# Tile 1's layer 0 in layer 1's second PSUM bank, and another order of the pair work and the gathers in step 2

## The chip, the cores and the metric

The kernel runs on one core of one Trainium2 chip. The metric is the device time of one execution in microseconds (us); the time shown is the median of three runs.

## The reference

512 samples have 32 embedding rows of 64 numbers each, gathered from 32 tables. Two layers of a compressed interaction network work on them, then a small three-layer MLP.

```python
def _cin_layer(h, x0, W, b):
    bsz, H, d = h.shape
    M = x0.shape[1]
    z = jnp.einsum('bhd,bmd->bhmd', h, x0).reshape(bsz, H * M, d)
    out = jnp.einsum('bcd,oc->bod', z, W) + b[None, :, None]
    return jax.nn.relu(out)
out0 = _cin_layer(inputs, inputs, W0, b0)      # 32 x 32 products -> 128 rows
next_hidden = out0[:, :half, :]                # 64 rows
direct0 = out0[:, half:, :]                    # 64 rows
direct1 = _cin_layer(next_hidden, inputs, W1, b1)   # 64 x 32 products -> 128 rows
result = jnp.concatenate([direct0, direct1], axis=1)
return jnp.sum(result, axis=-1)                # 192 numbers a sample
```

The 192 sums and 16 dense numbers then go through `relu(h @ W_top1 + b)`, `relu(h @ W_top2 + b)` and `@ W_top3`. Everything is float32.

## The kernel before

**Tiles and steps.** A tile is 8 samples: 8 x 64 = 512 columns. There are 64 tiles. A step i works on layer 0 of tile i and on layer 1 of tile i - 2 (`LAG`), so there are 66 steps; `steps` (L213) unrolls the first four, loops over groups of four, and unrolls the last. Each engine has its own program, written in the order in which it runs, and waits for the others by semaphores alone. An engine that waits holds everything behind it.

**Loads.** Pool gathers a tile's rows by indirect DMA into `emb` (two DMAs a tile, four tiles ahead, L354). SP stores them to `x_dram` and reads them back several times, so that the two factors of every product stand in the right partitions: `x4` and `s0` for layer 0 (`load0`), `s1` for layer 1 (`load1`), `x4p` and `z4p` for the pair product (`load_pair`, eight DMAs for two tiles). SP's order in step i is store(i+2), load0(i+1), load1(i-1), copies(i-1), and load_pair(i+1) in odd steps.

**Layer 0 of tile i.** ACT copies `x4` into the PSUM bank `f0` (`fixed0`, L404). DVE multiplies `s0` by it in two halves into `z0` (L618). PE multiplies by `w0x` (`pairs0`, four matmuls, L710) and adds one more product: for tiles 0 and 1 a small one of its own (`xn` by `w0n`, L717), for the others the pair product `z04` of two tiles at once (`rest0`, L720). The pair product is made in even steps: ACT copies `x4p` into `f0` (`fixed4`, L410), DVE multiplies it by `z4p` (`mult4`, L630), ACT copies the result to `z04` (L488), DVE subtracts to get the low part (`low0`, L633). All of layer 0 is summed in one PSUM bank, `out0`. ACT then reads it twice: `hidden` (L438) makes the 64 rows `hid`, `sums0` (L442) makes the 64 sums in eight instructions with an accumulator each. PE's `pairs0` of the next tile waits for both:

```python
if model > 0:
    pe.wait_ge(hid_done, i)
    pe.wait_ge(sum0_done, i)
```

**Layer 1 of tile t.** The 64 rows of `hid` are spread over 128 partitions, by SP's copies (`copies`, L306) and ACT's `fixed1` (L430) into the banks `f1`, or for tile 0 by two matmuls of PE with a selection matrix (`select1`, L775). DVE multiplies `s1` by `f1` in eight slots, in groups 0, (1, 2), 3, (4, 5), 7, 6 (`mult1`, L605). Slot 0 of even tiles is used as it is (L747, float32). Each other slot is split in a high and a low part: ACT makes the high part (`high`, L461 and L463), the low part is a subtraction, on Pool for slots 1, 2, 4, 5, 7 (L374) and on DVE for slots 3 and 6 (L578). PE multiplies each slot in two halves by three products (`split1`, L726, six matmuls a slot) and sums in one of the two banks of `out1`, by the parity of the tile (`acc1`). ACT reads them in `sums1` (L449) two steps later.

**Order in step 2** (`model == LAG`), the first step with layer 1. ACT: fixed4, hidden(1), sums0(1), the copy to `z04`, high of group 1, high of group 2, fixed0(3), high of groups 3 and 5. DVE: slot 0, mult4, slots 1 and 2, low0, slot 3, and so on. PE: pairs0(2), slot 0 of tile 0, rest0(2) with its wait for low0, then the split products. Pool: low parts of slots 1 and 2, the two gathers of tile 6, low parts of slots 4, 5, 7. In step 1 ACT does hidden(0), sums0(0), fixed0(2). PE's `select1` stands at the end of step 0.

Of the kernel before, what the change touches and what calls it, by code (L numbers as in the profile page):

```python
# [14 lines left out]
P = 128  # L15
# [24 lines left out]
def dlrm_tower(nc, dense, ids, offsets, table, Wt1, bt1, Wt2, bt2, Wt3, W0, b0, W1, b1, eye, out):  # L40
# [15 lines left out]
    with ExitStack() as ctx:  # L56
# [85 lines left out]
        def acc1(model):  # L142

            return out0[:, :] if model == TILES - 1 else out1[:, model % 2, :]

        def w_of(j):

# [198 lines left out]
        @block.gpsimd  # L346
        def _(pool):
            nc.gpsimd.memset(xn[:, :, :], 0.0).then_inc(xn_zero, 1)
            nc.gpsimd.memset(wtA[:, :], 0.0).then_inc(zeroed, 1)
            nc.gpsimd.memset(zA[:, :], 0.0).then_inc(zeroed, 1)  # L350
            pool.wait_ge(idx_ready, 1)

            def gather(indices, buf, j):
                pool.indirect_dma_start(  # L354
                    emb[:, buf, j, :], None, table,
                    bass.IndirectOffsetOnAxis(ap=indices.bitcast(U32), axis=0),
                ).then_inc(gathered[buf], 16)

            for t in range(UNROLL):
                for j in range(GJ):  # L360
                    gather(idx[:, t * GJ + j:t * GJ + j + 1], t, j)

            def body(i, model):
                if model + UNROLL < TILES:
                    buf = model % UNROLL
                    pool.wait_ge(stored[buf], landed(i, model, UNROLL, STORES))
                    nc.gpsimd.tensor_copy(idx_now[:, buf, :], idx[:, bass.ds((i + UNROLL) * GJ, GJ)]).then_inc(idx_copied, 1)
                    pool.wait_ge(idx_copied, i + 1)

                def low(k):  # L370
                    s = POOL_SLOTS[k]
                    g = [n for n in range(NG) if POOL_SLOTS[k] in GROUPS[POOL_GROUPS[n]][1]][0]
                    pool.wait_ge(hi_pool_done, NG * (i - LAG) + g + 1)
                    nc.gpsimd.tensor_tensor(z1_lo[:, s, :, :], z1[:, k, :, :], z1_hi[:, s, :, :].bitcast(F32),  # L374
                                            ALU.subtract).then_inc(lo_pool_done, 1)

                if model >= LAG:
                    low(0)
                    low(1)
                if model + UNROLL < TILES:  # L380
                    for j in range(GJ):
                        gather(idx_now[:, buf, j:j + 1], buf, j)
                if model >= LAG:
                    for k in range(2, NP - (model == STEPS - 1)):
                        low(k)

            steps(pool, body)

        @block.scalar
        def _(act):  # L390
# [41 lines left out]
            def hidden(t, model):  # L432
                act.wait_ge(prod0_done, 3 * t + 3)
                if model == 1:
                    act.wait_ge(f1_done, 1)
                elif model > 1:
                    act.wait_ge(hid4_in[(model - 1) % 2], spread(t - 1, model - 1))
                nc.scalar.activation(hid[:, :], out0[0:H, :], ACT.Relu, bias=b0_sb[0:H, :]).then_inc(hid_done, 1)  # L438

            def sums0(t):  # L440
                for r in range(TB):
                    done = nc.scalar.activation(junk[H:P, 0, r, :], out0[H:P, r * D:(r + 1) * D], ACT.Relu,  # L442
                                                bias=b0_sb[H:P, :], accum_out=zA[H:P, bass.ds(t * TB + r, 1)])
                done.then_inc(sum0_done, 1)

# [26 lines left out]
            def body(i, model):  # L472
                t, mt = i - LAG, model - LAG
                pair = model % 2 == 0
                if mt >= 1:
                    fixed1(t, mt)
                if LAG <= model < TILES and pair:
                    fixed4(i)
                if 1 <= model <= TILES:
                    hidden(i - 1, model - 1)  # L480
                if pair:
                    if 1 <= model <= TILES:
                        sums0(i - 1)
                    if LAG <= model < TILES:
                        act.wait_ge(mult4_done, i)
                        if model > LAG:
                            act.wait_ge(prod0_done, 3 * i)
                        nc.scalar.activation(z04[:, :], f0[:, :], ACT.Copy).then_inc(hi0_done, 2)  # L488
                if mt >= 1:
                    high(t - 1, mt - 1, 4)  # L490
                if not pair:
                    if mt >= 0:
                        high_first(t, mt)
                    if 1 <= model <= TILES:
                        sums0(i - 1)
                if mt >= 0:
                    high(t, mt, 1)
                    high(t, mt, 2)
                if mt >= 2 and pair:
                    sums1(t - 2, mt - 2)  # L500
                if model + 1 < TILES:
                    fixed0(i + 1, model + 1)
                if mt >= 2 and not pair:
                    sums1(t - 2, mt - 2)
                if mt >= 0:
                    high(t, mt, 3)
                    high(t, mt, 5)
# [27 lines left out]
        def _(dve):  # L535
# [72 lines left out]
            def body(i, model):  # L608
# [28 lines left out]
                dve.wait_ge(f1_done, t + 1)  # L637
                dve.wait_ge(s1_in[mt % 2][0], landed(t, mt, 2, S1S))
                mult1(t, mt, 0)
                if first_of_pair:  # L640
                    mult4()
                mult1(t, mt, 1)
                if first_of_pair:
                    low0()
                if mt % 2 == 1:
                    low_first(t)
# [3 lines left out]
                mult1(t, mt, 2)  # L650
                dve.wait_ge(s1_in[mt % 2][1], landed(t, mt, 2, S1S))
                mult1(t, mt, 3)
                low(t, 0)
                if model < STEPS - 1:
                    mult1(t, mt, 4)
                dve.wait_ge(lo_vec_done, NV * t + 1)
# [20 lines left out]
        def _(pe):  # L677
# [23 lines left out]
            def pairs0(i, model):  # L701
                if model == 0:
                    pe.wait_ge(w_hi_done, 2)
                if model > 0:
                    pe.wait_ge(hid_done, i)
                    pe.wait_ge(sum0_done, i)
                for k in range(2):
                    pe.wait_ge(mult0_done, 2 * i + k + 1)
                    for h in range(2):
                        last = nc.tensor.matmul(out0[:, :], w0x[:, 2 * k + h, :], z0[:, k, h, :],  # L710
                                                start=(k == 0 and h == 0), stop=False)
                    last.then_inc(prod0_done, 1)

            def rest0(i, model):
                if model < 2:
                    pe.wait_ge(multn_done, model + 1)
                    nc.tensor.matmul(out0[:, :], w0n[:, :], xn[:, model, :], start=False, stop=True).then_inc(prod0_done, 1)  # L717
# [12 lines left out]
            def first1(t, model):  # L730

                if model == 0:
                    pe.wait_ge(w_hi_done, 2 + C1 + NE)
                    pe.wait_ge(w_lo_done, C1)
                if model == TILES - 1:
                    pe.wait_ge(hid_done, TILES)
                    pe.wait_ge(sum0_done, TILES)
# [40 lines left out]
            def body(i, model):  # L778
# [3 lines left out]
                    first1(i - LAG, model - LAG)  # L782
                if model < TILES:
                    rest0(i, model)
                if model == 0:
                    select1()
                if model >= LAG:
                    split1(i - LAG, model - LAG)
# [53 lines left out]
```

## Time and profile before

| | |
|---|---|
| median of 3 runs | 1020.06 us (1019.53 to 1021.25) |
| the profiled execution | 1020.47 us, of it the span 1018.6 us |
| mean granted TensorE clock | 0.993 |
| busy: PE, DVE, ACT, POOL | 992.2, 969.6, 939.7, 893.7 us |
| weight loads (PEld) | 690.1 us |
| DMA | 282.98 MB, mean 278 GB/s |

The span is the time from the first to the last instruction of the profiled execution. PE is TensorE, DVE VectorE, ACT ScalarE, POOL GpSimd, SP SyncE; L605 is line 605 of the kernel. A granted clock of 1.00 is 2.4 GHz and 0.50 is 1.2 GHz. Idle time in brackets is the engine's own, with the instruction that ended it; names leave out buffer numbers, so `f` is `f0` or `f1`, `out` is `out0` or `out1`, and `z` one of several product tiles.

### The profile page before, as it was taken

Reading aid. Unit: us, or ns where it says so; the run is one execution under the profiler, and the core shown is the slowest. Engines: PE = TensorE matmul, PEld = TensorE weight load, DVE = VectorE, ACT = ScalarE, POOL = GpSimd, SP = SyncE. Lnnn points to the kernel's source line nnn. Section 1 sums busy time; section 2 is a strip of 40 time slices with the busy share of each in tenths; the row PEclk is TensorE's granted clock in tenths of the full one; section 3 lists DMA queues with packets and bytes.
Section 4 is the critical chain, followed back from the end, with each engine's and each line's share of the span. In section 5 each row is a group of like instructions: output and inputs, shape, how many; then the busy total and the mean of one; then the engine's idle time right before and its main releaser. Section 6 shows DMA issues by size and latency. Waiting matters only on the chain. (4 is left out here: it accounts for less than half of the span.)

```text
span 1018.6 us, 17141 instructions
## 1 busy us (share of the span) xinstructions
PE 992.2 (97%) x3665; PEld 690.1 (68%) x3665; DVE 969.6 (95%) x802; ACT 939.7 (92%) x2676; POOL 893.7 (88%) x514
## 2 busy tenths in 40 slices
PE   4799999999999999999999999999999999999998
PEld 2366676677667667667767766766766776776675
DVE  4799999999999999999999999999999999999984
ACT  2589999999999999999999999999999999999985
POOL 5289999999999999999999999999999999998781
PEclk8899999999999999999999999999999999999999
DMA  7978889888889888888987888888888898888530
GB/s 234 377 274 281 282 301 323 285 289 282 276 284 320 319 281 288 262 285 302 324 292 273 300 264 296 309 312 294 273 294 272 294 324 307 275 294 289 190 90 1
DMA packets 101107, 282.98 MB, mean 278 GB/s; under 512 B 16369, under 2 KB 33521, under 8 KB 84578
## 3 DMA queue, kind: packets, MB, share of 16 engines
q1 hardware_dynamic: 96034, 278.55, 78.9%
q0 software_dynamic: 4096, 4.20, 1.6%
q10 hardware_dynamic: 960, 0.03, 0.1%
q8 instruction: 6, 0.10, 0.0%
q14 instruction: 11, 0.09, 0.0%
HBM read 241.31 MB, written 8.39 MB: 245 GB/s over the span
## 5 line engine op out<-in xcount | busy, mean ns | idle before, releaser
L374 POOL TENSOR_TENSOR z_lo<-z,z_hi 128x1024 fp32r<-128x1024 f32 x319 | 759.8, 2407 | 71.4 <-ACT z_hi L461 60.8
L726 PE MATMUL out<-z_hi,w_hi 128*128 128x512 f32 x960 | 393.3, 410 | 2.6 <-POOL z_lo L374 2.3
L726 PE MATMUL out<-z_lo,w_hi 128*128 128x512 f32 x960 | 379.6, 395 | 0.0
L726 PE MATMUL out<-z_hi,w_lo 128*128 128x512 f32 x960 | 379.5, 395 | 0.0
L605 DVE TENSOR_TENSOR z<-s,f 128x2048 f32<-128x2048 f32 x191 | 368.2, 1928 | 1.0
L461 ACT ACTIVATE z_hi<-z 128x2048 fp32r<-128x2048 f32 x191 | 310.8, 1643 | 3.4 <-DVE z L605 1.9
L710 PE MATMUL out<-z,w0x 128*128 128x512 f32 x512 | 235.2, 603 | 11.0 <-issue 6.4
L726 PEld LDWEIGHTS out<-z_hi,w_hi 128*128 128x128 f32 x960 | 180.5, 188 | 61.7 <-issue 14.8
L726 PEld LDWEIGHTS out<-z_hi,w_lo 128*128 128x128 f32 x960 | 180.6, 188 | 48.9 <-issue 7.7
L726 PEld LDWEIGHTS out<-z_lo,w_hi 128*128 128x128 f32 x960 | 180.5, 188 | 43.5
L605 DVE TENSOR_TENSOR zv<-s,f 128x1024 f32<-128x1024 f32 x160 | 196.2, 1227 | 3.6
L710 PEld LDWEIGHTS out<-z,w0x 128*128 128x128 f32 x512 | 98.6, 193 | 113.2 <-issue 107.7
L618 DVE TENSOR_TENSOR z<-s,f 128x1024 f32<-128x1024 f32 x128 | 152.7, 1214 | 16.6 <-DMA s<-x_dram 8.7
L578 DVE TENSOR_TENSOR z_lo<-zv,z_hi 128x1024 fp32r<-128x1024 f32 x128 | 156.0, 1218 | 5.2 <-ACT z_hi L463 5.2
L449 ACT ACTIVATE junk<-out,b_sb 128x64 f32<-128x64 f32 x512 | 152.3, 331 | 3.0 <-PE out L726 3.0
L442 ACT ACTIVATE junk<-out,b_sb 64x64 f32<-64x64 f32 x512 | 151.2, 308 | 1.6
L354 POOL DMA_INDIRECT emb<-in_tables,idx_now x120 | 116.2, 968 | 27.4 <-issue 21.7
L463 ACT ACTIVATE z_hi<-zv 128x1024 fp32r<-128x1024 f32 x128 | 133.3, 1042 | 4.2 <-DVE zv L605 3.4
L449 ACT ACTIVATION_READ_ACCUMULATOR junk<-out,b_sb (+1 forms) x512 | 115.0, 225 | 0.0
L442 ACT ACTIVATION_READ_ACCUMULATOR junk<-out,b_sb (+1 forms) x512 | 101.5, 198 | 0.0
L430 ACT ACTIVATE f<-hid 128x1024 f32<-128x1024 f32 x63 | 67.9, 1077 | 0.0
L438 ACT ACTIVATE hid<-out,b_sb 64x512 f32<-64x512 f32 x64 | 44.4, 694 | 20.5 <-PE out L720 15.6
(91 smaller groups left out, 463.6 us busy)
## 6 DMA issues: line engine op xcount, KB each, us to landing
s<-x_dram SPq DMA_DIRECT2D x128, 1024.0 KB, 8.1
s<-x_dram SPq DMA_DIRECT2D x128, 512.0 KB, 5.6
hid<-hid SPq DMA_DIRECT2D x126, 256.0 KB, 6.4
x<-x_dram SPq DMA_DIRECT2D x64, 256.0 KB, 3.9
x_dram<-emb SPq DMA_DIRECT2D x64, 128.0 KB, 3.2
x4p<-x_dram SPq DMA_DIRECT2D x124, 64.0 KB, 2.3
z4p<-x_dram SPq DMA_DIRECT2D x124, 64.0 KB, 2.2
emb<-in_tables,idx_now POOLq DMA_INDIRECT x120, 6.2
```

What stands on the lines that cost most here:

```text
L354: pool.indirect_dma_start(emb[:, buf, j, :], None, table, bass.IndirectOffsetOnAxis(ap=indices.bitcast(U32), axis=0),).then_inc(gathered[b ...
L374: nc.gpsimd.tensor_tensor(z1_lo[:, s, :, :], z1[:, k, :, :], z1_hi[:, s, :, :].bitcast(F32), ALU.subtract).then_inc(lo_pool_done, 1)
L430: nc.scalar.activation(f1[:, :, :], hid4[:, model % 2, :, :], ACT.Copy).then_inc(f1_done, 1)
L442: done = nc.scalar.activation(junk[H:P, 0, r, :], out0[H:P, r * D:(r + 1) * D], ACT.Relu, bias=b0_sb[H:P, :], accum_out=zA[H:P, bass.ds(t ...
L449: done = nc.scalar.activation(junk[:, 1, r, :], acc1(model)[:, r * D:(r + 1) * D], ACT.Relu, bias=b1_sb[:, :], accum_out=zB[:, bass.ds(t * ...
L461: nc.scalar.activation(z1_hi[:, a:a + n, :, :], z1[:, k:k + n, :, :], ACT.Copy).then_inc(hi_pool_done, 1)
L463: nc.scalar.activation(z1_hi[:, a, :, :], zv[:, :, :], ACT.Copy).then_inc(hi_vec_done, 1)
L578: nc.vector.tensor_tensor(z1_lo[:, a, :, :], zv[:, :, :], z1_hi[:, a, :, :].bitcast(F32), ALU.subtract).then_inc(lo_vec_done, 1)
L605: nc.vector.tensor_tensor(dst, s1[:, mt % 2, j:j + n, :].unsqueeze(2).broadcast_to([P, n, 2, N]), f1[:, :, :].unsqueeze(1).broadcast_to([P ...
L618: nc.vector.tensor_tensor(z0[:, k, :, :], s0[:, buf, 2 * k:2 * k + 2, :], f0[:, :].unsqueeze(1).broadcast_to([P, 2, N]), ALU.mult).then_in ...
L710: last = nc.tensor.matmul(out0[:, :], w0x[:, 2 * k + h, :], z0[:, k, h, :], start=(k == 0 and h == 0), stop=False)
L726: last = nc.tensor.matmul(acc1(model), w[:, j, h, :], z[:, j, h, :], start=(j == 0 and h == 0 and n == 0), stop=(stop and h == 1 and n == 2))
```

## The change

Three edits, all in the first four steps.

1. Tile 1's layer 0 is summed in the second bank of `out1`, which layer 1 does not use before tile 1 gets there in step 3 (`acc0`). PE's `pairs0(1)` no longer waits for `hidden(0)` and `sums0(0)` but for the weights whose transposes passed through that bank, `pairs0(2)` waits for tile 0's readers alone, and layer 1 of tile 1 waits for tile 1's. `select1` moves from the end of step 0 to the end of step 1. ACT does fixed0(2) between hidden(0) and sums0(0).
2. In step 2, ACT does hidden(1), sums0(1), high of group 1, fixed4, high of group 2, the copy to `z04`, high of group 3, fixed0(3), high of group 5; DVE does mult4 after slots 4 and 5 and low0 after the low part of slot 3.
3. In step 2, Pool issues the gathers of tile 6 behind all five low parts.

```diff
+        def acc0(model):
+            return out1[:, 1, :] if model == 1 else out0[:, :]
...
-                if model + UNROLL < TILES:
+                def gathers():
                     for j in range(GJ):
                         gather(idx_now[:, buf, j:j + 1], buf, j)
+                if model + UNROLL < TILES and model != LAG:
+                    gathers()
                 if model >= LAG:
                     for k in range(2, NP - (model == STEPS - 1)):
                         low(k)
+                if model == LAG:
+                    gathers()
...
+                if model == 1:
+                    hidden(i - 1, model - 1)
+                    fixed0(i + 1, model + 1)
+                    sums0(i - 1, model - 1)
+                    return
+                if model == LAG:
+                    hidden(i - 1, model - 1)
+                    sums0(i - 1, model - 1)
+                    high(t, mt, 1)
+                    fixed4(i)
+                    high(t, mt, 2)
+                    act.wait_ge(mult4_done, i)
+                    nc.scalar.activation(z04[:, :], f0[:, :], ACT.Copy).then_inc(hi0_done, 2)
+                    high(t, mt, 3)
+                    fixed0(i + 1, model + 1)
+                    high(t, mt, 5)
+                    return
...
-                if first_of_pair:
+                if first_of_pair and mt > 0:
                     mult4()
                 mult1(t, mt, 1)
-                if first_of_pair:
+                if first_of_pair and mt > 0:
                     low0()
...
                 mult1(t, mt, 3)
+                if mt == 0:
+                    mult4()
                 low(t, 0)
+                if mt == 0:
+                    low0()
...
-                if model > 0:
-                    pe.wait_ge(hid_done, i)
-                    pe.wait_ge(sum0_done, i)
+                if model == 1:
+                    pe.wait_ge(w_hi_done, 2 + C1 + NE)
+                    pe.wait_ge(w_lo_done, C1)
+                elif model > 1:
+                    pe.wait_ge(hid_done, 1 if model == 2 else i)
+                    pe.wait_ge(sum0_done, 1 if model == 2 else i)
...
+                if model == 1:
+                    pe.wait_ge(hid_done, 2)
+                    pe.wait_ge(sum0_done, 2)
...
-                if model == 0:
+                if model == 1:
                     select1()
```

The order on PE in steps 0 to 2, before (L710 is `pairs0`, L717 the small product, L775 the selection):

```order
L710 MATMUL out0<-z0,w0x 128x512 x4
L717 MATMUL out0<-z1x,w0n 128x512
L775 MATMUL f1<-hid,sel 128x512 x2
L710 MATMUL out0<-z0,w0x 128x512 x4
L717 MATMUL out0<-z1x,w0n 128x512
L710 MATMUL out0<-z0,w0x 128x512 x4
L747 MATMUL out1<-z1x,w1x 128x512 x2
L720 MATMUL out0<-z04,w04 128x512
```

and now, the same places with the new line numbers:

```order
L744 MATMUL out0<-z0,w0x 128x512 x4
L751 MATMUL out0<-z1x,w0n 128x512
L744 MATMUL out1<-z0,w0x 128x512 x4
L751 MATMUL out1<-z1x,w0n 128x512
L812 MATMUL f1<-hid,sel 128x512 x2
L744 MATMUL out0<-z0,w0x 128x512 x4
L784 MATMUL out1<-z1x,w1x 128x512 x2
L754 MATMUL out0<-z04,w04 128x512
```

The five matmuls of tile 1 write `out1` and stand ahead of the selection.

The order on DVE in step 2, before, from layer 1's first multiply to the layer-0 multiply of step 3:

```order
L605 TENSOR_TENSOR z1x<-s1,f1 128x1024 [waits prod0_done,s1_in00,f1_done]
L630 TENSOR_TENSOR f0<-z4p,f0 128x512 [waits f4_done]
L605 TENSOR_TENSOR z1<-s1,f1 128x2048
L633 TENSOR_TENSOR z04<-f0,z04 64x512 [waits hi0_done]
L605 TENSOR_TENSOR zv<-s1,f1 128x1024
L605 TENSOR_TENSOR z1<-s1,f1 128x2048 [waits s1_in01]
L578 TENSOR_TENSOR z1_lo<-zv,z1_hi 128x1024 [waits hi_vec_done]
L605 TENSOR_TENSOR z1<-s1,f1 128x1024
L605 TENSOR_TENSOR zv<-s1,f1 128x1024 [waits lo_vec_done]
L618 TENSOR_TENSOR z0<-s0,f0 128x1024 [waits prod0_done,s0_in10,f0_done]
```

and now:

```order
L632 TENSOR_TENSOR z1x<-s1,f1 128x1024 [waits prod0_done,s1_in00,f1_done]
L632 TENSOR_TENSOR z1<-s1,f1 128x2048
L632 TENSOR_TENSOR zv<-s1,f1 128x1024
L632 TENSOR_TENSOR z1<-s1,f1 128x2048 [waits s1_in01]
L657 TENSOR_TENSOR f0<-z4p,f0 128x512 [waits f4_done]
L605 TENSOR_TENSOR z1_lo<-zv,z1_hi 128x1024 [waits hi_vec_done]
L660 TENSOR_TENSOR z04<-f0,z04 64x512 [waits hi0_done]
L632 TENSOR_TENSOR z1<-s1,f1 128x1024
L632 TENSOR_TENSOR zv<-s1,f1 128x1024 [waits lo_vec_done]
L645 TENSOR_TENSOR z0<-s0,f0 128x1024 [waits prod0_done,s0_in10,f0_done]
```

The two operations on the pair product (L657, L660) moved behind the multiplies of slots 1 to 5; nothing was added.

The order on ACT in steps 1 and 2, before:

```order
L438 ACTIVATE hid<-out0,b0_sb 64x512
L442 ACTIVATE junk,zA<-out0,b0_sb 64x64 x8
L404 ACTIVATE f0<-x4 128x512
L410 ACTIVATE f0<-x4p 128x512
L438 ACTIVATE hid<-out0,b0_sb 64x512
L442 ACTIVATE junk,zA<-out0,b0_sb 64x64 x8
L488 ACTIVATE z04<-f0 128x512
L461 ACTIVATE z1_hi<-z1 128x2048
L463 ACTIVATE z1_hi<-zv 128x1024
L404 ACTIVATE f0<-x4 128x512
```

and now:

```order
L447 ACTIVATE hid<-out0,b0_sb 64x512
L413 ACTIVATE f0<-x4 128x512
L453 ACTIVATE junk,zA<-out0,b0_sb 64x64 x8
L447 ACTIVATE hid<-out1,b0_sb 64x512
L453 ACTIVATE junk,zA<-out1,b0_sb 64x64 x8
L472 ACTIVATE z1_hi<-z1 128x2048
L419 ACTIVATE f0<-x4p 128x512
L474 ACTIVATE z1_hi<-zv 128x1024
L498 ACTIVATE z04<-f0 128x512
L472 ACTIVATE z1_hi<-z1 128x2048
L413 ACTIVATE f0<-x4 128x512
```

The copy of the pair rows (L410, now L419) moved from ahead of tile 1's hidden rows and sums to behind the first high part, and the copy to `z04` behind two high parts.

## Rows read from the trace of the kernel before

**Rows 1.** Windows; PE, PEld, DVE, ACT, POOL busy us, PE clock, DMA share, GB/s.

```profile
20.12:41.33 21.21, 14.01 (x24) 5.10 (x25) 14.42 (x19) 8.14 (x38) 0.18 (x1) 0.82 1.02 357
41.33:60.17 18.84, 18.01 (x55) 11.12 (x56) 17.99 (x14) 14.98 (x28) 13.99 (x9) 0.88 0.89 330
...
106.00:137.00 31.00, 31.00 (x117) 21.87 (x117) 30.67 (x25) 30.16 (x93) 29.08 (x17) 1.00 0.84 289
```

**Rows 2.** Waits of DVE, 42.7 to 960 us: total, times, longest us.

```profile
DVE z L618 <- PE out L710: 0.3, 2, 0.2
```

**Rows 3.** Timeline of PE: start us, duration us, line, operation, [idle before it].

```profile
26.34 1.12 PE L717 MATMUL out<-z1x,w0n 64*128 64x512 f32 x2
28.23 1.98 PE L775 MATMUL f<-hid,sel 64*128 64x512 f32 x4 [0.77 <-ACT hid L438]
30.76 3.67 PE L710 MATMUL out<-z,w0x 128*128 128x512 f32 x8 [0.54 <-issue]
34.36 1.12 PE L717 MATMUL out<-z1x,w0n 64*128 64x512 f32 x2
41.33 5.91 PE L710 MATMUL out<-z,w0x 128*128 128x512 f32 x8 [5.85 <-issue]
...
48.39 0.80 PE L720 MATMUL out<-z,w 128*128 128x512 f32 x1
...
60.17 3.60 PE L710 MATMUL out<-z,w0x 128*128 128x512 f32 x8
...
72.00 0.50 PE L726 MATMUL out<-z_hi,w_hi 128*128 128x512 f32 x1 [0.67 <-POOL z_lo L374]
...
76.35 3.60 PE L710 MATMUL out<-z,w0x 128*128 128x512 f32 x8
```

**Rows 4.** Timeline of POOL, a gather and two low parts.

```profile
48.79 0.99 POOL L354 DMA_INDIRECT emb<-in_tables,idx_now  x1 [0.16 <-issue]
...
60.06 4.74 POOL L374 TENSOR_TENSOR z_lo<-z,z_hi 128x1024 fp32r<-128x1024 f32 x2 [1.77 <-ACT z_hi L461]
...
72.37 2.42 POOL L374 TENSOR_TENSOR z_lo<-z,z_hi 128x1024 fp32r<-128x1024 f32 x1 [0.42 <-ACT z_hi L461]
```

**Rows 5.** Timeline of DVE, steps 2 and 3.

```profile
35.67 1.21 DVE L605 TENSOR_TENSOR z1x<-s,f 128x1024 f32<-128x1024 f32 x1
38.15 0.70 DVE L630 TENSOR_TENSOR f<-z4p,f 128x512 f32<-128x512 f32 x1 [1.26 <-ACT f L410]
38.75 2.28 DVE L605 TENSOR_TENSOR z<-s,f 128x2048 f32<-128x2048 f32 x1
41.95 0.69 DVE L633 TENSOR_TENSOR z<-f,z 64x512 fp32r<-64x512 f32 x1 [0.92 <-ACT z L488]
...
49.54 2.34 DVE L618 TENSOR_TENSOR z<-s,f 128x1024 f32<-128x1024 f32 x2
...
53.15 1.23 DVE L605 TENSOR_TENSOR zv<-s,f 128x1024 f32<-128x1024 f32 x1
```

**Rows 6.** Timeline of ACT, steps 1 to 3.

```profile
30.68 0.60 ACT L404 ACTIVATE f<-x 128x512 f32<-128x512 f32 x1
37.45 0.60 ACT L410 ACTIVATE f<-x4p 128x512 f32<-128x512 f32 x1 [6.16 <-DMA z4p<-x_dram]
...
41.26 0.60 ACT L488 ACTIVATE z<-f 128x512 fp32r<-128x512 f32 x1
41.88 1.91 ACT L461 ACTIVATE z_hi<-z 128x2048 fp32r<-128x2048 f32 x1
...
50.59 1.02 ACT L430 ACTIVATE f<-hid 128x1024 f32<-128x1024 f32 x1
```

**Rows 7.** Window 39.00 to 42.40 us; columns as in rows 1.

```profile
39.00:42.40 3.40, 1.07 (x2) 0.58 (x3) 2.48 (x2) 3.35 (x18) 0.00 (x0) 0.50 1.02 423
```

**Rows 8.** Source line 306, copies of hid(1), 36 to 42 us: landing.

```profile
DMA to landing us min/median/max: 7.0/7.3/7.5
```

**Rows 9.** Tile emb, gathers and stores, whole run: landing.

```profile
DMA to landing us min/median/max: 1.8/4.9/8.3
```

More of the change, by code:

```diff
@@ L437, in hidden, with sums0 @@
                     act.wait_ge(hid4_in[(model - 1) % 2], spread(t - 1, model - 1))
-                nc.scalar.activation(hid[:, :], out0[0:H, :], ACT.Relu, bias=b0_sb[0:H, :]).then_inc(hid_done, 1)
-            def sums0(t):
+                nc.scalar.activation(hid[:, :], acc0(model)[0:H, :], ACT.Relu, bias=b0_sb[0:H, :]).then_inc(hid_done, 1)
+            def sums0(t, model):
+                if model == 1:
+                    act.wait_ge(sum0_done, 1)
                 for r in range(TB):
-                    done = nc.scalar.activation(junk[H:P, 0, r, :], out0[H:P, r * D:(r + 1) * D], ACT.Relu,
+                    done = nc.scalar.activation(junk[H:P, 0, r, :], acc0(model)[H:P, r * D:(r + 1) * D], ACT.Relu,
                                                 bias=b0_sb[H:P, :], accum_out=zA[H:P, bass.ds(t * TB + r, 1)])
@@ L482, in body @@
                     if 1 <= model <= TILES:
-                        sums0(i - 1)
+                        sums0(i - 1, model - 1)
                     if LAG <= model < TILES:
                         act.wait_ge(mult4_done, i)
-                        if model > LAG:
-                            act.wait_ge(prod0_done, 3 * i)
+                        act.wait_ge(prod0_done, 3 * i)
                         nc.scalar.activation(z04[:, :], f0[:, :], ACT.Copy).then_inc(hi0_done, 2)
@@ L494, in body @@
                     if 1 <= model <= TILES:
-                        sums0(i - 1)
+                        sums0(i - 1, model - 1)
                 if mt >= 0:
@@ L709, in pairs0 @@
                     for h in range(2):
-                        last = nc.tensor.matmul(out0[:, :], w0x[:, 2 * k + h, :], z0[:, k, h, :],
+                        last = nc.tensor.matmul(acc0(model), w0x[:, 2 * k + h, :], z0[:, k, h, :],
                                                 start=(k == 0 and h == 0), stop=False)
@@ L716, in rest0 @@
                     pe.wait_ge(multn_done, model + 1)
-                    nc.tensor.matmul(out0[:, :], w0n[:, :], xn[:, model, :], start=False, stop=True).then_inc(prod0_done, 1)
+                    nc.tensor.matmul(acc0(model), w0n[:, :], xn[:, model, :], start=False, stop=True).then_inc(prod0_done, 1)
                     return
@@ L784, in body @@
                     rest0(i, model)
-                if model == 0:
+                if model == 1:
                     select1()
```

## Prediction

> **What bounds the kernel now.** I read four views: the windows (who is full, at which clock, how full the DMA engines are), the waits of DVE, the timelines of the first 77 us, and the landing times of the DMAs. Steps are numbered as in the loop: step i does layer 0 of tile i and layer 1 of tile i - 2.
>
> In the steady stretch PE is busy 31.00 of 31 us and DVE 30.67 [rows 1], and from 42.7 us to 960 us DVE waits for nothing except twice for PE, 0.3 us in all [rows 2]. So neither of the two has room from about 43 us on: whatever moves DVE's work of step 3 to an earlier time moves everything behind it. The steady stretch itself is not touched by the change.
>
> The early stretch is another matter. Between 41.33 and 60.17 us PE gets a mean clock of 0.88 [rows 1] and after it still waits for Pool's low parts (0.67 us at 72.00) [rows 3]. Pool in turn waits for ACT (0.42 us before its low part at 72.37) [rows 4], and ACT for DVE. Step 4 of PE begins at 76.35, right behind the products of the low part that Pool ended at 74.79 [rows 3, 4]. Up to there the end is therefore set by DVE, through ACT and Pool, and no longer by PE's own work. What DVE does is to be seen in [rows 5]: it starts layer 1's first multiply (tile 0, slot 0) at 35.67, waits 1.26 us for ACT's f4, then 0.92 us for ACT's copy of the pair product, and reaches step 3's layer-0 multiply at 49.54. From 35.67 to 49.54 are 13.87 us, of which 2.18 are those two waits.
>
> Why 35.67, and why these waits? ACT ends tile 0's eight sums before PE may write the one layer-0 bank again: the next thing on ACT starts at 30.68 and PE's four matmuls of tile 1 at 30.76 [rows 3, 6]. DVE's layer-0 multiplies of tile 2 follow those matmuls, then comes 35.67. The pair copy lands at 37.4 (ACT idle 6.16 us) and holds hidden(1) and sums0(1), which stand behind it on ACT, until 38.05; the copy that DVE's low0 needs starts only at 41.26 [rows 5, 6].
>
> **Term 1, tile 1's sums in the other bank, the selection behind them.** PE no longer waits for ACT. It ends tile 0's last product at 26.34 + 1.12 = 27.46 and goes straight on: tile 1's four matmuls, 3.60 us from their start to the product that follows them (30.76 to 34.36), that product 1.12, the selection into f1 1.98 [rows 3]. f1 is ready at 27.46 + 3.60 + 1.12 + 1.98 = 34.16. This is an addition, too: the selection was done at 30.21 before, now it comes later by 3.95 us, and it is what DVE's first layer-1 multiply will wait for. Tile 2's layer-0 multiplies are done before that: with PE's start at 30.76 they were done by 35.67 [rows 5], 4.9 us later, so now by 32.4. DVE starts layer 1 at about 34.2 in place of 35.67: **gain 1.5 us**. No row shows a product with 64 weight rows followed directly by one with 128. From the good side the hand-over costs nothing and the product's modelled tail of some 0.3 us overlaps, gain 1.8; from the bad side PE resumes only at 28.23, where it resumed before for the selection, gain 0.7. I take 27.46, the end in the row.
>
> **Term 2, the pair's work behind slots 1 and 2.** DVE now goes on from slot 0 to slots 1 and 2, slot 3 and slots 4 and 5 before mult4. In [rows 5], step 2 without its waits lasts 13.87 - 2.18 = 11.69 us, and the same operations are all still there. Does a wait come back? On ACT hidden(1) starts when f1 is ready (34.2), it and the sums take 41.26 - 38.05 = 3.2 us [rows 6], so 37.4; the high part of slots 1 and 2 takes 1.91 us (the row at 41.88), 39.4 (DVE has them ready at 37.6); the pair copy landed at 37.4, so f4 is ready at 40.0. DVE comes to mult4 at about 34.2 + 1.2 + 2.3 + 1.2 + 2.3 = 41.2 by the durations of [rows 5] (1.21 for one slot, 2.28 for two), behind f4. mult4 ends 0.7 us later, ACT's copy 0.6 us after that, and DVE spends some 1.2 us on low(0) in between, so low0 finds it ready. Both waits go: **gain 2.2 us**. Bounds: 0.9 if one of them is replaced in full by a new wait (the 1.26 one goes, the other doubles in part), 2.5 if the small gaps between operations shrink as well. DVE's step-3 multiply then starts at 49.54 - 3.7 = 45.8.
>
> **What costs nothing, and under which cover.** In step 2 PE waits for lo0 before it may begin layer 1's split products; lo0 comes at about 43.4 instead of close to 48.39. Those products took 11.8 us with their waits (48.39 to 60.17) [rows 3], so PE ends them near 54, while ACT's sums of tile 2, which PE needs for step 3, end 3.7 us earlier than before too, near 54. PE then has until the low part of step 4's first ACT work, 74.79 - 3.7 = 71.1, before it is the late one; step 3 needs 15 us, so 69. Pool's gathers of tile 6 were issued at 48.79, between low parts [rows 4]; now they stand behind all five. Pool gets the last of these at about 52 (its four others begin when ACT's first high part ends, near 39.5, and five take 12 us), issues until 54.5 and is free for step 3's first low part, which ACT releases at 60.06 - 3.7, near 56.3: covered by 1.8 us. SP's store(6) waits for the rows of these gathers, with load0(5), load1(3) and copies(3) behind it. The longest gather in the whole run took 8.3 us to land [rows 9], so at worst 53.4 + 8.3 = 61.7 against the store's 60.92 before; the loads behind it are not due for more than ten microseconds. Nothing is lost unless that grows.
>
> **DMA.** The DMA engines are full until 41.33 (share 1.02 of their time) and nearly so until 60.17 (0.89) [rows 1]. The copies of hid(1) were issued at 38.8 and 39.4 and took 7.0 and 7.5 us [rows 8]: they landed at about 45.8 and 46.9. They will be issued at 34.9, but what stands ahead of them, tile 1's layer-1 rows, is the same, so I leave the landing at 46.9. f1 of tile 1 (1.02 us of ACT, at 50.59 before [rows 6]) is then ready at 48.0. DVE needs it at 53.15 - 3.7 = 49.4 [rows 5]. Slack 1.4 us. The Trainium skill, DMA: Bandwidth & Descriptors, section on queues, rings and completion order, has each engine consume its ring in order while completion across DMAs is not first in, first out: by the first half the landing stays where it is, by the second it could slip, which is the second rival.
>
> **The sum.** 1.5 + 2.2 = 3.7 us. The profiled execution has a span of 1018.6 and took 1020.47; it would be 1014.9 and 1016.8. The median of the runs is 0.4 us under the profiled run, so the number is 1020.06 - 3.7 = 1016.4. What a measurement of this kernel can tell from no change is about 0.2%, 2.0 us.
>
> **Rivals.**
> 1. *More than that, PE's own start counts* (chance 0.06). PE begins step 3 at about 54 instead of 60.17, 6 us earlier. If Pool's and ACT's low and high parts closed up behind it, the end would move by up to 5.6 us, to 1014.5. Against it: DVE has no wait left after 42.7 that could shrink [rows 2], and PE cannot pass Pool.
> 2. *The wait comes back as a wait for hid(1)* (0.09). If its copies complete only behind tile 4's three layer-0 loads, which are issued right behind them (1.3 MB, at the 357 GB/s of the full engines [rows 1] 3.6 us), they land at 50.5 and f1 is ready at 51.6, 2.2 us too late, and 1.5 us of gain are left: 1018.6, within the 0.2%. For it: the engines are full there. Against it: 1.4 us of slack. The same time results when one of the two ACT waits is replaced in full and the hand-over takes its bad end.
> 3. *PE at its low clock in the dense stage* (0.05; the slower side). PE was idle 35.48 to 41.33 [rows 3], the granted clock fell to 0.50 (1.2 GHz) [rows 7] and, by the mean of 0.88 over 18.84 us, stayed there for 4.5 us after work began [rows 1]. The same four matmuls took 5.91 us there and 3.67 at full clock [rows 3]. Those were cheap ones with nobody waiting. Now PE idles from 38 to 43.4 and resumes with the 42 split products. If all of them ran at half clock, their some 10.5 us without waits would become 21: 64.4, and step 3 would end at 79.4 against 76.35 before, 3.0 us slower: 1023.1. It begins to cost once PE starts step 3 later than 71.1 - 15 = 56, that is when the low clock lasts more than about 4 us beyond 43.4 with no wait to hide it, and it makes the kernel slower once it lasts some 12. The 4.5 us of the trace speak for at most a fraction of a microsecond. The Trainium skill, TensorE: Matmul & The Clock Gate, Part 1, says that an idle array is throttled to half rate and only sustained activity releases it; by that rule the low clock returns here, and ends soon, as the trace has it.
> 4. *The change doesn't do what it says* is in rival 2: the bank is free but the order of ACT brings the same waits again.
>
> **Chances and range.** Forecast 0.80, rivals 0.06, 0.09, 0.05. Bounds of the two terms: 0.7 + 0.9 = 1.6 and 1.8 + 2.5 = 4.3 us, so 1018.5 and 1015.8; with rival 1 and half a microsecond of scatter between runs below, and most of rival 2 left out above, the range is 1015.0 to 1018.3. Faster by over 0.2% (under 1018.0): the forecast but for its bad ends, and rival 1, 0.84. Within 0.2%: 0.11. Slower: 0.05.
>
> **What would show it.** Right: DVE's first layer-1 multiply at about 34.2, its step-3 layer-0 multiply at 45.8 with no wait for ACT in between; PE's four matmuls of tile 1 beside ACT's sums; PE's step 4 at 72.6; equal pair length after that, span 1014.9. Wrong: a new wait of DVE for f1 near 49; PE below full clock beyond 50 us; step 4 of PE not moved although DVE is; SP held at store(6) beyond 62.

## The result, and the profile after

| | before | after |
|---|---|---|
| median of 5 runs | 1020.06 us (1019.53 to 1021.71) | 1015.26 us (1014.64 to 1015.97) |
| ratio, 95% interval | | 0.9949 (0.9938 to 0.9961) |
| the profiled execution, its span | 1020.47, 1018.6 us | 1014.64, 1012.8 us |

The kernel is faster by 5.2 us by the ratio (4.0 to 6.3), and by 4.8 us by the two medians, where 3.7 were forecast. 1020.06 us times the ratio is 1014.9, just under the range's low end of 1015.0. The direction and the mechanism were forecast; the forecast gain was too small, by 1.5 us by the ratio and 1.1 by the medians. The profiled execution is the fastest of the five.

The windows of the profile after, columns as in [rows 1]: first the same early stretch, then two windows inside step 2 for PE's clock, PE's step 3, and the steady stretch.

```profile
20.12:41.33 21.21, 16.80 (x35) 6.27 (x34) 18.73 (x23) 12.59 (x41) 3.72 (x3) 0.96 1.02 364
...
43.00:45.00 2.00, 2.00 (x6) 1.55 (x5) 2.00 (x3) 1.02 (x1) 2.00 (x2) 0.50 1.02 380
46.00:53.00 7.00, 7.00 (x32) 5.64 (x31) 6.83 (x6) 6.82 (x21) 5.06 (x4) 1.00 1.03 423
53.12:70.50 17.38, 15.42 (x59) 10.49 (x58) 17.29 (x14) 15.61 (x39) 15.68 (x11) 1.00 0.78 239
106.00:137.00 31.00, 31.00 (x118) 21.85 (x117) 30.69 (x24) 29.52 (x85) 29.07 (x18) 1.00 0.85 299
```

Against [rows 1] DVE is busy 18.73 of the first 21.21 us, before 14.42. The steady stretch is as it was. DVE's timeline from step 1 on, which answers to [rows 5]:

```profile
24.36 2.33 DVE L645 TENSOR_TENSOR z<-s,f 128x1024 f32<-128x1024 f32 x2
...
28.03 1.22 DVE L645 TENSOR_TENSOR z<-s,f 128x1024 f32<-128x1024 f32 x1 [0.75 <-ACT f L413]
...
32.18 1.22 DVE L632 TENSOR_TENSOR z1x<-s,f 128x1024 f32<-128x1024 f32 x1 [1.48 <-PE f L812]
33.32 2.28 DVE L632 TENSOR_TENSOR z<-s,f 128x2048 f32<-128x2048 f32 x1
...
38.84 0.69 DVE L657 TENSOR_TENSOR f<-z4p,f 128x512 f32<-128x512 f32 x1
...
40.69 0.69 DVE L660 TENSOR_TENSOR z<-f,z 64x512 fp32r<-64x512 f32 x1
...
43.68 2.35 DVE L645 TENSOR_TENSOR z<-s,f 128x1024 f32<-128x1024 f32 x2
...
47.30 1.23 DVE L632 TENSOR_TENSOR zv<-s,f 128x1024 f32<-128x1024 f32 x1
```

Layer 1 begins at 32.18 instead of 35.67 (3.49 us earlier). Neither mult4 (38.84) nor low0 (40.69) waits. Step 3's layer-0 multiply starts at 43.68 instead of 49.54, 5.86 us earlier, and the span is 5.8 us shorter. Behind 1.48 us of waiting for the selection there is nothing left to wait for but PE, as in [rows 2]; these are all the waits of DVE from 31.9 to 960 us (in all, times, longest):

```profile
DVE z1x L632 <- PE f L812: 1.5, 1, 1.5
DVE z L645 <- PE out L744: 0.2, 1, 0.2
```

PE's timeline, which answers to [rows 3]:

```profile
24.01 1.12 PE L751 MATMUL out<-z1x,w0n 64*128 64x512 f32 x2
25.70 3.67 PE L744 MATMUL out<-z,w0x 128*128 128x512 f32 x8 [0.57 <-DVE z L645]
29.30 1.12 PE L751 MATMUL out<-z1x,w0n 64*128 64x512 f32 x2
30.27 1.88 PE L812 MATMUL f<-hid,sel 64*128 64x512 f32 x4
...
41.44 0.50 PE L754 MATMUL out<-z,w 128*128 128x512 f32 x1 [3.95 <-DVE z L660]
...
42.01 0.39 PE L760 MATMUL out<-z_hi,w_lo 128*128 128x512 f32 x1
...
42.90 0.63 PE L760 MATMUL out<-z_hi,w_lo 128*128 128x512 f32 x1
...
53.12 3.60 PE L744 MATMUL out<-z,w0x 128*128 128x512 f32 x8
...
63.79 0.50 PE L760 MATMUL out<-z_hi,w_hi 128*128 128x512 f32 x1 [1.27 <-POOL z_lo L378]
...
66.14 0.50 PE L760 MATMUL out<-z_hi,w_hi 128*128 128x512 f32 x1 [0.69 <-POOL z_lo L378]
...
70.50 3.59 PE L744 MATMUL out<-z,w0x 128*128 128x512 f32 x8
```

Tile 1's four matmuls (25.70) no longer wait for ACT's sums of tile 0, which began only at 28.02 (ACT's rows below). The selection (30.27, 1.88 us) releases DVE at 32.18. PE starts step 3 at 53.12, 7.05 us earlier than before, and gives the lead back to Pool: it waits 1.27 us at 63.79 and 0.69 us at 66.14. Its step 4 starts at 70.50 instead of 76.35, 5.85 us earlier: DVE's shift, not its own.

ACT, first tile 0's hidden rows and the first of its sums, then fixed4 and where it waits for the copies of hid(1), and the landing of these copies (issued at 33.57 and 34.21), which answer to [rows 6] and to [rows 8]:

```profile
25.17 0.68 ACT L447 ACTIVATE hid<-out,b_sb 64x512 f32<-64x512 f32 x1 [3.27 <-PE out L751]
...
28.02 0.31 ACT L453 ACTIVATE junk<-out,b_sb 64x64 f32<-64x64 f32 x1
...
37.45 0.58 ACT L419 ACTIVATE f<-x4p 128x512 f32<-128x512 f32 x1
...
45.90 1.03 ACT L439 ACTIVATE f<-hid 128x1024 f32<-128x1024 f32 x1 [1.07 <-DMA hid<-hid]
```

```profile
DMA to landing us min/median/max: 11.2/11.4/11.7
```

The copies were issued 5.2 us earlier than before and took 11.2 and 11.7 us instead of 7.0 and 7.5. They landed at 44.8 and 45.9, one microsecond earlier. The same transfers stood ahead of them in SP's order as before. The f1 of tile 1 was ready at 45.90 + 1.03 = 46.93, and DVE took it at 47.30: 0.4 us of slack, where 1.4 was forecast.

### The profile page after: what moved, and what is told of

The parts are those of the page before. It is cut to its first block and busy times, and to the rows that moved or that the text cites. A ratio compares the mean times of both kernels' runs of the same rounds, so it can differ in the third digit from the quotient of the medians.

```text
span 1012.8 us, 17142 instructions
## 1 busy us (share of the span) xinstructions
PE 990.3 (98%) x3665; PEld 690.2 (68%) x3665; DVE 969.4 (96%) x802; ACT 938.5 (93%) x2676; POOL 893.4 (88%) x514
## 5 line engine op out<-in xcount | busy, mean ns | idle before, releaser
L744 PE MATMUL out<-z,w0x 128*128 128x512 f32 x512 | 231.9, 596 | 4.3 <-DVE z L645 4.3
L447 ACT ACTIVATE hid<-out,b_sb 64x512 f32<-64x512 f32 x64 | 44.3, 692 | 21.3 <-PE out L754 16.2
```

The costliest lines, as they stand in the source:

```text
L744: last = nc.tensor.matmul(acc0(model), w0x[:, 2 * k + h, :], z0[:, k, h, :], start=(k == 0 and h == 0), stop=False)
```

## The experiments

Each is compared with runs of the kernel before on the same chip; their medians there lay between 1020.89 and 1021.02 us. Twelve kernels ran, the changed one again among them. Two starting points recur in all the profiles, and the table at the end of this section puts them together. Medians of five to eleven runs leave about 0.1% of doubt, 1 us, and more where only five ran; where a difference is smaller than that, the text goes by the profiles.

**1. The bank alone.** Edit 1 as it is, steps 2's orders and the gathers as before:

```diff
-                if model == LAG:
-                    hidden(i - 1, model - 1)
...
-                if first_of_pair and mt > 0:
+                if first_of_pair:
                     mult4()
```

> The kernel before with edit 1 alone (tile 1's layer 0 in the other bank, select1 at the end of step 1, fixed0(2) ahead of sums0(0)); ACT's and DVE's order in step 2 and the gathers as before. Theory (the pair rows' landing near 37 us holds f4, hidden(1) and sums0(1), whatever comes before): DVE's first layer-1 multiply moves from 35.7 to 32 to 34, but its wait for f4 grows by as much, the step-3 layer-0 multiply stays at 49.5 and the time at 1020, within 0.5 us of before. Rival (each edit gives its own term): the multiply of step 3 comes 1.5 to 3.5 us earlier, time 1016.5 to 1018.5.

Measured: 1020.97 us, ratio 0.9998 (0.9989 to 1.0007). The waits of DVE from 31 to 60 us:

```profile
DVE f L644 <- ACT f L417: 3.5, 1, 3.5
...
DVE z1x L619 <- PE f L795: 1.5, 1, 1.5
DVE z L647 <- ACT z L502: 0.9, 1, 0.9
```

DVE began layer 1 at 34.35, 1.3 us earlier than in [rows 5], and then waited 3.5 us for f4 instead of 1.26. Its f4 began only at 38.38, when the pair rows had landed, and the step-3 multiply came at 50.48. The bank gives nothing by itself: the wait behind it grows.

**2. The order alone.** Edit 2 on the kernel before, in one bank:

```diff
+                if model == LAG:
+                    hidden(i - 1, model - 1)
+                    sums0(i - 1)
+                    high(t, mt, 1)
+                    fixed4(i)
...
-                if first_of_pair:
+                if first_of_pair and mt > 0:
                     mult4()
```

> The kernel before with edit 2 alone (pair work of ACT and DVE behind the slots in step 2); one layer-0 bank, select1 and gathers as before. Theory: DVE starts layer 1 at 35.7 as before, the two waits for ACT (2.2 us) go, step 3's layer-0 multiply at 47.2, time 2.3 us shorter, 1017.7. Rival (the waits come back, because hidden(1) and sums0(1) still stand ahead of the high part on ACT and pairs0(2) still waits for them): under 0.8 us, 1019.3 or more.

Measured: 1017.62 us, ratio 0.9967 (0.9955 to 0.9979), 3.4 us. The number meets the expected 1017.7, but only because the kernel before stood at 1020.89 here: the gain is more than the 2.3 of the theory. Its DVE starts layer 1 at 35.33, right behind its own layer-0 multiplies of tile 2, and step 3's multiply 11.50 us later:

```profile
46.83 2.35 DVE L630 TENSOR_TENSOR z<-s,f 128x1024 f32<-128x1024 f32 x2
```

The order gives 3.4 us alone and 5.2 with the bank, so the bank adds about 1.8 us once the order is there; no run of the two kernels overlaps in time (1016.82 and more with the order alone, 1016.47 and less with both).

**3. The gathers back.** The changed kernel with Pool's gathers between its low parts, as before:

```diff
-                if model + UNROLL < TILES and model != LAG:
+                if model + UNROLL < TILES:
                     gathers()
...
-                if model == LAG:
-                    gathers()
```

> The changed kernel with Pool's gathers of tile 6 back between its low parts in step 2. Theory (DVE sets the pace, Pool's low parts of step 2 are early enough either way): same as the changed kernel within 0.4 us, 1015.3; PE ends step 2 up to 1.5 us later without effect. Rival (PE's step 2 counts): 1 to 2.3 us slower than the changed kernel, 1016.3 to 1017.6.

Measured: 1015.98 us, ratio 0.9953 (0.9940 to 0.9967); the changed kernel has 0.9949 and 0.9944. PE started step 3 at 54.77 there, 1.65 us later than in the profile after, and DVE's step-3 multiply was 0.84 us later, all of it from a later start of layer 1 (33.02). The median lies 0.2 and 0.7 us above the two of the changed kernel, where at most 0.4 was expected; five runs do not tell that from nothing. In the profile the 11.50 us of step 2 and the 969.1 us behind it are those of the changed kernel, so PE's own lead is worth nothing there, and edit 3 shows no gain.

**4. and 5. The selection twice**, in the changed kernel and in the kernel before:

```diff
-                for half in range(2):
+                for half in (0, 1, 0, 1):
                     last = nc.tensor.matmul(f1[:, half, :], sel[:, half, :], hid[:, :], start=True, stop=True)
```

> The changed kernel with the two selection matmuls issued twice (same result): f1 comes some 1.7 us later. Theory (f1 is what DVE's first layer-1 multiply waits for, and DVE has no slack after it): the whole kernel 1.7 us longer than the changed one, 1017.0. Rival (another wait, such as the pair rows or hid(1), has taken over): under 0.6 us longer.

> The kernel before with the two selection matmuls issued twice: PE's tile-1 matmuls start up to 1.2 us later. Theory (before, the pair rows' landing hides this part of the start): DVE's wait for f4 shrinks instead, time within 0.5 us of before. Rival (the start always counted): 1 to 1.7 us slower, 1021 to 1021.8.

Measured: in the changed kernel 1017.19 us, ratio 0.9964 (0.9950 to 0.9978), 1.4 to 1.9 us more than the two measurements of the changed kernel (1015.81 and 1015.26); the selection took 3.59 instead of 1.88 us. In the kernel before 1021.06 us, ratio 0.9999 (0.9990 to 1.0008). The same 1.7 us on PE count in full after the change and nothing before it. (In the kernel before, DVE's wait for f4 did not shrink as expected; it was 2.4 us, because the pair rows let f4 begin only at 38.76 in that profile.) So the path over f1 is the one that the change opened, and the term for it was rightly put there.

**6. and 7. PE kept busy ahead of step 0**, in the changed kernel and in the kernel before, into the bank that layer 0 has not yet used:

```diff
             last.then_inc(dense_t_done, 1)
+            for _ in range(18):
+                nc.tensor.matmul(out0[:, 0:P], ident[:, :], ident[:, :], start=True, stop=True)
```

> The changed kernel with 18 added 128-column matmuls into the idle layer-0 bank ahead of step 0, so that PE doesn't go idle there and step 0 runs at the granted clock of 1.00. Theory (PE's step 0 lies on the path that the change opened, and its clock makes the runs differ): tile 0's last product ends near 23.5, DVE's first layer-1 multiply at 31 to 32.2, time 1014.2 to 1014.9, with less spread between runs than the changed kernel's 1.3 us. Rival (DVE's low weights and the loads set that start whatever PE's clock): 1015.3, spread as before.

> The kernel before with the same 18 matmuls. Theory (the start is hidden behind the landing of the pair rows): within 0.5 us of before, though tile 0's last product ends 2 to 3 us earlier than at 27.5. Rival (the clock of step 0 counted before too): 1 to 2.5 us faster.

Measured: in the changed kernel 1016.05 us (1015.17 to 1017.13), ratio 0.9956 (0.9943 to 0.9970): no gain, and a spread of 2.0 us instead of less than 1.3. The rival that DVE sets this start was nearer, and the profile says why (PE's timeline, then the windows, columns as in [rows 1]):

```profile
23.32 1.12 PE L753 MATMUL out<-z1x,w0n 64*128 64x512 f32 x2
26.46 5.37 PE L746 MATMUL out<-z,w0x 128*128 128x512 f32 x8 [2.02 <-DVE z L645]
31.76 1.12 PE L753 MATMUL out<-z1x,w0n 64*128 64x512 f32 x2
```

```profile
19.00:24.00 5.00, 4.55 (x10) 1.65 (x10) 3.90 (x10) 0.60 (x1) 0.18 (x1) 1.00 1.02 373
...
26.00:30.00 4.00, 3.54 (x5) 1.65 (x6) 2.13 (x4) 1.82 (x10) 0.00 (x0) 0.61 0.96 386
```

Step 0 ran at a granted clock of 1.00 and its small product started at 23.32, earlier than in any other profile. Then PE waited 2.02 us for DVE, whose multiplies of tile 1 stand behind its eight low weights and came at 25.11, and the clock was at 0.61 of full on average from 26 to 30 us: tile 1's matmuls took 5.37 us instead of 3.67. Two conditions meet there, PE's end of step 0 and DVE's multiply; the faster clock moved one of them, and the other took over. The Trainium skill, TensorE: Matmul & The Clock Gate, Part 1, has an idle array throttled to half rate; this trace agrees in that the low clock came behind PE's idle 2.02 us. In the kernel before the matmuls gave 1020.05 us, ratio 0.9994 (0.9985 to 1.0003), although DVE began layer 1 at 33.01, 2.7 us earlier: its wait for f4 was 4.58 us. By the ratio that is 0.6 us and by the medians 1.0, between the theory (within 0.5) and its rival (1 to 2.5), and the interval holds no change; it is the profile, with its step-3 multiply at 50.17, that speaks for the theory.

**8. PE kept busy in its gap of step 2.** The changed kernel with 18 matmuls into the free second bank ahead of the wait for lo0:

```diff
+                if model == LAG:
+                    pe.wait_ge(sum0_done, 2)
+                    for _ in range(18):
+                        nc.tensor.matmul(out1[:, 1, 0:P], ident[:, :], ident[:, :], start=True, stop=True)
                 pe.wait_ge(lo0_done, i - model % 2)
```

> The changed kernel with 18 added 128-column matmuls into the free second bank while PE waits for low0 in step 2, so that the granted clock doesn't fall to 0.50 there. Theory (PE's lead of a few us over Pool in step 3 covers the low clock of the split products): same as the changed kernel within 0.4 us, 1015.3; the split products at 1.00 throughout and PE at step 3 about a microsecond earlier at most. Rival (the low clock costs): 1 us or more faster than the changed kernel, 1014.3 or less.

Measured: 1015.58 us, ratio 0.9956 (0.9942 to 0.9969), the same as the changed kernel. In the profile after the granted clock was 0.50 from 43 to 45 us; here, same window:

```profile
43.00:45.00 2.00, 2.00 (x10) 1.63 (x9) 2.00 (x3) 1.03 (x1) 2.00 (x2) 1.00 1.04 356
```

The clock stayed at 1.00, PE began step 3 at 52.29 instead of 53.12, and neither the time nor the 969.2 us behind DVE's step-3 multiply moved. The low clock in the dense stage, rival 3, is there, and no cost of it shows.

**9. The pair rows first.** The kernel before with one step of SP's queue changed:

```diff
+                if model == 1:
+                    load_pair(i + 1, model + 1)
                 if 0 <= model + 1 - LAG < TILES:
                     load1(i + (1 - LAG), model + 1 - LAG)
...
-                if model % 2 == 1 and model + 1 < TILES:
+                if model % 2 == 1 and 1 < model < TILES - 1:
```

> The kernel before with SP issuing the eight pair copies of step 2 ahead of tile 0's layer-1 rows instead of behind them; nothing else. Theory (before, the landing of the pair rows sets the step-3 multiply, 12.1 us behind f4's start): the rows land near 32, ACT no longer waits for them, DVE's wait for f4 goes and low0's shrinks to some 0.5 us; step 3's multiply at 47.9, time about 2 us under before, 1018.9. Rival (the landing isn't what counts, or tile 0's rows, now landing later, take over): within 0.5 us of before.

Measured: 1018.77 us, ratio 0.9978 (0.9969 to 0.9987), 2.2 us. ACT's timeline shows what f4 now follows:

```profile
35.16 0.60 ACT L412 ACTIVATE f<-x4p 128x512 f32<-128x512 f32 x1 [4.59 <-DVE z L620]
```

It waits for DVE's multiply of tile 2 and no longer for a DMA, and starts at 35.16. DVE's step-3 multiply follows at the same 12.1 us as before:

```profile
47.26 2.34 DVE L620 TENSOR_TENSOR z<-s,f 128x1024 f32<-128x1024 f32 x2
```

Only the order of the loads was changed, so this is the direct proof that before the change the landing of the pair rows set the time.

**10. and 11. An earlier selection**, on top of the changed kernel. In 10 PE does the selection ahead of tile 1's small product, and DVE does slots 1 and 2 ahead of slot 0 for tile 0; in 11 also this (ACT's order and SP's, cut):

```diff
                 if model == LAG:
                     hidden(i - 1, model - 1)
-                    sums0(i - 1, model - 1)
                     high(t, mt, 1)
+                    high(t, mt, 2)
                     fixed4(i)
-                    high(t, mt, 2)
...
                     fixed0(i + 1, model + 1)
+                    sums0(i - 1, model - 1)
                     high(t, mt, 5)
...
+                if model == LAG:
+                    copies(i - 1, model - 1)
                 if 0 <= model + 1 - LAG < TILES:
                     load1(i + (1 - LAG), model + 1 - LAG)
-                if 1 <= model - 1 < TILES:
+                if 1 <= model - 1 < TILES and model != LAG:
                     copies(i - 1, model - 1)
```

> The changed kernel with the selection ahead of tile 1's small product on PE, and DVE's slots 1 and 2 ahead of slot 0 for tile 0. Theory (f1 sets the start of layer 1): DVE begins layer 1 1.0 us earlier, at about 31.5; but mult4 then waits up to 0.3 us for f4, low(0) up to 0.4 us for ACT, and f1 of tile 1 for the landing of hid(1): 0.2 to 0.5 us faster than the changed kernel. Rival (nothing behind it is near): the full 1.0 us faster.

> As the one with the earlier selection, and in step 2 ACT does both first high parts ahead of fixed4 and sums0(1) behind fixed0(3), and SP issues the copies of hid(1) ahead of tile 1's layer-1 rows. Theory: the new waits go too, step 3's multiply 11.5 us behind the start of layer 1, 1.0 us faster than the changed kernel, 1014.4. Rival (the landing of the pair rows near 36.4 to 38 is the next bound): 0.5 us or less.

Measured: 10 gives 1015.41 us, ratio 0.9947 (0.9933 to 0.9960); 11 gives 1014.72 us (1014.41 to 1016.43), ratio 0.9942 (0.9929 to 0.9956), beside 1015.81 us and 0.9944 for the changed kernel measured with them. The profile of 10 has the small new waits that were expected (0.3 us for f1 of tile 1, 0.2 us for the high part), that of 11 has none, with its step-3 multiply at 43.29. Counted from the start of step 0's small product, that multiply comes 18.48 us later in 10 and 18.21 in 11, and 19.06, 19.07 and 19.06 in 3, 8 and 12: the path is shorter by 0.6 and 0.9 us. But the start-up of single executions scatters by more than the 1 us at stake, and five runs do not separate 11 from the changed kernel. Whether its time is better is open.

**12. The changed kernel again.**

> The changed kernel once more, on the same chip as the others of this call, to compare them with. By the first measurement 4.8 to 5.2 us under before; in its profile DVE's step-3 multiply 11.5 us behind its first layer-1 multiply, and the span 969.1 us behind that.

Measured: 1015.81 us (1014.64 to 1016.47), ratio 0.9944 (0.9931 to 0.9958).

**What the twelve profiles say together.** S is the start of DVE's step-3 multiply of layer 0, L that of its first multiply of layer 1, F that of ACT's fixed4 of step 2, all in us:

| profile | F | L | S | S - F | S - L | span | span - S |
|---|---|---|---|---|---|---|---|
| before | 37.45 | 35.67 | 49.54 | 12.09 | 13.87 | 1018.6 | 969.1 |
| 1 bank alone | 38.38 | 34.35 | 50.48 | 12.10 | 16.13 | 1019.6 | 969.1 |
| 5 before, selection twice | 38.76 | 35.80 | 50.85 | 12.09 | 15.05 | 1020.0 | 969.2 |
| 7 before, PE kept busy | 38.09 | 33.01 | 50.17 | 12.08 | 17.16 | 1019.4 | 969.2 |
| 9 pair rows first | 35.16 | 34.97 | 47.26 | 12.10 | 12.29 | 1016.2 | 968.9 |
| 2 order alone | 40.60 | 35.33 | 46.83 | 6.23 | 11.50 | 1015.8 | 969.0 |
| after | 37.45 | 32.18 | 43.68 | 6.23 | 11.50 | 1012.8 | 969.1 |
| 3 gathers back | 38.29 | 33.02 | 44.52 | 6.23 | 11.50 | 1013.6 | 969.1 |
| 4 after, selection twice | 39.91 | 34.64 | 46.14 | 6.23 | 11.50 | 1015.3 | 969.2 |
| 6 after, PE kept busy | 39.90 | 34.63 | 46.14 | 6.24 | 11.51 | 1015.3 | 969.2 |
| 8 after, PE busy in step 2 | 37.22 | 31.95 | 43.45 | 6.23 | 11.50 | 1012.6 | 969.2 |
| 12 after again | 38.58 | 33.31 | 44.81 | 6.23 | 11.50 | 1014.0 | 969.2 |

Three things are constant. The span ends 969 us behind S in every kernel, whatever was done to PE, Pool or the clock. With the old order S stands 12.1 us behind F, and F follows the landing of the pair rows, except in 9, where they land early. With the new order S stands 11.50 us behind L, and L follows the selection, except in 2, where the one bank is kept and L follows DVE's own multiplies of tile 2. (10 and 11, where DVE's slots are in another order, have S at 44.42 and 43.29 and spans of 1013.6 and 1012.6, 969.2 and 969.3 behind it.)

## Where the prediction was right, and which step failed

- *DVE has no slack behind 43 us, and what moves its step-3 multiply moves the end.* Right: the last column of the table is 968.9 to 969.2. Rival 1 (PE's own start) is refuted: PE was 7.05 us early at step 3 and 5.85 at step 4, and experiments 3 and 8 moved PE's step 3 to 54.77 and 52.29 without a change in the 11.50 us from L to S or in the 969 us behind S.
- *Term 2, the two waits go: 2.2 us.* Right. From L to S DVE took 11.50 us instead of 13.87, 2.37 us; the working from single durations had f4 ready ahead of mult4, and it was (38.03 against 38.84).
- *Term 1, 35.67 becomes 34.2: 1.5 us.* This is the step that failed, by size. In the profile after, L is 32.18, a term of 3.49 us; in the other executions that start alike (3, 8 and 12) it is 33.02, 31.95 and 33.31. Part of it is in the hand-overs, which I took from durations. In experiment 3 PE goes on without a gap:

```profile
25.46 1.12 PE L749 MATMUL out<-z1x,w0n 64*128 64x512 f32 x2
26.51 3.70 PE L742 MATMUL out<-z,w0x 128*128 128x512 f32 x8
30.14 1.12 PE L749 MATMUL out<-z1x,w0n 64*128 64x512 f32 x2
31.10 1.88 PE L810 MATMUL f<-hid,sel 64*128 64x512 f32 x4
```

  Tile 1's matmuls start 1.05 us behind the start of tile 0's small product (I took 1.12), the selection starts 0.96 behind tile 1's small product (1.12) and takes 1.88 (1.98). From the small product of step 0 to L it is 7.56 us in 3 and 12 and 7.57 in 8, where I had 7.82: 0.3 us. In the profile after it is even 8.17, because PE waited 0.57 us for DVE before tile 1 (25.70). The rest, and in the profile after all of it, is the starting point itself. I took the small product of step 0 from one execution, at 26.34; it stood at 24.01 in the profile after, and at 25.46, 24.38 and 25.75 in 3, 8 and 12. The new path begins there, and so takes over every tenth of it. The same kernel had it at 25.75 in 12, so most of the 2.33 us by which the profile after began early is the luck of that execution and not the change.
- *The sum against the median.* The starting side of the sum was taken from one execution as well. In [rows 6] the pair rows let fixed4 start at 37.45; in three other profiles with the old order and the same queue it was 38.38, 38.76 and 38.09. With span - S = 969.1 and 1.87 us around the span, the median of 1020.9 that the kernel before had beside the experiments means S near 49.9, F near 37.8. The profiled execution of before was a fairly early one on this side and a late one on the other; both made the difference look small. Experiment 2 fits that: 3.4 us for the order alone, where the waits of one profile gave 2.2. By the same sum the changed kernel's median of 1015.26 means S near 44.3, 1.5 us ahead of the forecast 45.8; 0.2 of that is term 2, 0.3 the hand-overs, and some 1.0 an earlier start. These shares are estimates from the profiles; no run separates them.
- *The bounds.* 4.3 us was my upper bound. It left the starting points fixed and varied only what the edit touched, so it ended at 1015.8, and the allowance for rival 1 and for scatter took the range down to 1015.0 and no further.
- *Cover of the gathers.* Right, but narrower than thought. Pool issued the last gather until 53.39 and began step 3's first low part at 54.20, 0.8 us later where 1.8 were forecast. SP's store(6) went at 59.27 us, before at 60.92; with the gathers back it went at 56.30, without a gain that shows.
- *hid(1).* Nearly right that the landing stays for all the earlier issue: 45.9 against 46.9. That the queue ahead of the copies holds them fits the full DMA engines (share 1.02 from 43 to 45 us), but no run tested it. The slack was 0.4 us and not 1.4, because DVE was earlier; the wait for hid(1) of rival 2 was nearer than it looked. In experiment 10 it came, with 0.3 us.
- *PE's low clock in the dense stage.* Right that it would be there and end soon (0.50 from 43 to 45 us, full from 46), and in experiment 8 its removal changed nothing that shows.
- *That each edit gives its own term.* The prediction added two terms. They are not independent: the bank alone gives 0, the order alone 3.4, both 5.2. With the old order S is F + 12.1, with the new one L + 11.5, and only the order takes F off the path.

What stays open is why the start-up itself differs between executions. The first multiply of DVE, which waits for the first landing of layer 0's rows, started at 18.6 to 18.9 us in before, 1, 2, 5 and 7, and at 16.6 to 18.3 us in the others. I did not find whether that is chance or the program.

## What to carry to other kernels

Where a kernel is rigid behind some point, find the one start that everything behind it follows, and read it in several executions before summing on it: a change that opens a new path to that start also hands it the scatter of the path's own beginning. Where two paths meet in one start, the later one counts, and their gains do not add: shortening the earlier path alone gave nothing (ratio 0.9998), and the same edit gave some 1.8 us once the later path was out of the way. An engine that gets ahead of the one that feeds it only waits later: PE's 7 us at step 3 were 5.85 at step 4.

## What the runs showed that was not expected

- Keeping PE's clock up in one idle stretch opened another one behind it, with a low clock after it, in the one profile of experiment 6: step 0's small product started at 23.32 instead of 24.0 to 25.8, PE waited 2.02 us for DVE, and tile 1's four matmuls took 5.37 us instead of 3.67.
- In step 2 the granted clock fell only after PE had resumed at 41.44: the split products up to 42.24 lasted 0.39 to 0.43 us, those from 42.48 to 45.03 lasted 0.62 to 0.63, and from 45.89 on it was 0.39 and 0.40 again.
- With the DMA engines full, 5.2 us of earlier issue were worth 1 us of earlier landing.
